# A two-step top-p graph network: who moves the search threshold between the levels

**Profiler page.** The page is one execution under the profiler, slowest core; times in us unless marked ns, Lnnn a source line. Parts: engine busy times, 40 slices in busy tenths (PEclk is TensorE's granted clock), DMA queues, the critical chain, the costliest instruction groups (busy, mean ns, idle before and its releaser), DMA issues.

```text
span 4301.1 us, 47315 instructions
## 1 busy us (share of the span) xinstructions
PE 3043.8 (71%) x13600; PEld 1523.8 (35%) x13650; DVE 3139.2 (73%) x4955; ACT 1776.8 (41%) x2456; POOL 1243.2 (29%) x1437
## 2 busy tenths in 40 slices
PE   4379999999999999654655767555657566755676
PEld 3244444444444444322222323222323232322332
DVE  4588788788878878528787767868677766787672
ACT  3344444444444544233443434343434443444431
POOL 3201000100000100012434544444533445334451
PEclk6689999999999999876877888777878878877788
DMA  4212112212221222140100001000000100001000
GB/s 156 66 42 84 66 69 73 77 64 73 77 73 61 76 75 69 53 157 1 41 24 24 24 33 40 24 24 24 27 30 24 40 24 28 29 27 37 24 25 33
DMA packets 101745, 217.20 MB, mean 50 GB/s; under 512 B 25524, under 2 KB 42164, under 8 KB 94897
## 3 DMA queue, kind: packets, MB, share of 16 engines
q1 hardware_dynamic: 101552, 215.44, 14.7%
HBM read 136.17 MB, written 79.23 MB: 50 GB/s over the span
## 4 chain that ended last, share of the span: by engine, by line
issue 37%; POOLq 21%; PE 19%; DVE 14%; POOL 4%; DMA 1%; another core or an unknown queue 1%; ACT 1%; SPq 1%; DVEq 1%; ACTq 0%
DVE masked L744 7%; POOLq L444 6%; POOLq L413 4%; POOLq L415 2%; PE pZ L1014 2%; PE pL L1049 2%; PE pT L1059 2%; PE pA L1076 2%; PE pA L1077 2%; PE pA L1078 2%; PE pR L1077 2%; PE pR L1078 2%; PE pR L1076 2%; POOL more_cols L436 2%; POOLq L446 2%
## 5 line engine op out<-in xcount | busy, mean ns | idle before, releaser
L744 DVE SCALAR_TENSOR_TENSOR masked<-E,cols 128x3327 bf16<-128x3327 f32 x342 | 1270.2, 3714 | 22.0 <-issue 0.5
L553 ACT ACTIVATE ring<-pT 128x512 f16<-128x512 f32 (+1 forms) x546 | 307.1, 566 | 1071.3 <-PE pT L1059 1071.3
L1059 PE MATMUL pT<-ident,E 128*128 128x128 f32 x1352 | 240.9, 313 | 659.7 <-DVE cols L942 600.3
L1076 PE MATMUL pA<-XA,ring 128*128 128x512 f16 x1352 | 532.6, 394 | 0.0
L1077 PE MATMUL pA<-XA,ring 128*128 128x512 f16 x1352 | 530.2, 392 | 0.0
L1078 PE MATMUL pA<-XA,ring 128*128 128x512 f16 x1352 | 527.1, 390 | 0.0
L1049 PE MATMUL pL<-K,qs 128*128 128x512 bf16 (+1 forms) x1042 | 301.0, 439 | 281.2 <-DMA qs<-q_dram 232.3
L408 POOL TENSOR_TENSOR more_cols<-more_cols 128x1 f32<-128x1 f32 x100 | 186.5, 1865 | 1066.8 <-ACT unread L542 1066.8
L730 DVE TENSOR_SCALAR_CACHE_REDUCE E<-pL 128x512 f32<-128x512 f32 (+1 forms) x364 | 230.5, 653 | 350.3 <-PE pL L1049 346.2
L540 ACT ACTIVATE unread<-E,more_cols 128x3327 uint8<-128x3327 f32 x100 | 307.1, 3071 | 364.5 <-POOL more_cols L422 363.7
L1059 PEld LDWEIGHTS pT<-ident,E 128*128 128x128 f32 x1352 | 189.2, 161 | 747.0 <-issue 528.9
(11 more groups left out here) (176 smaller groups left out, 5031.8 us busy)
## 6 DMA issues: line engine op xcount, KB each, us to landing
AD<-rt_dram SPq DMA_DIRECT2D x26, 1664.0 KB, 6.9
AD<-in_adj_dram SPq DMA_DIRECT2D x25, 1663.5 KB
rt_dram<-ring SPq DMA_DIRECT2D x156, 256.0 KB, 2.0
zt<-h_plus_z SPq DMA_DIRECT2D x52, 256.0 KB, 2.7
h_plus_z<-XN SPq DMA_DIRECT2D x26, 256.0 KB, 2.1
xa_next<-xah SPq DMA_DIRECT2D x26, 256.0 KB, 2.0
h_plus_z<-zt SPq DMA_DIRECT2D x26, 256.0 KB, 2.1
XA<-xa_next SPq DMA_DIRECT2D x2, 3328.0 KB, 20.6
```

Source lines behind the costliest of these rows:

```text
L553: nc.scalar.activation(ring[slot][:, 0:m, 0:P], pT[bank][:, 0:m, :], ACT.Copy).then_inc(hi_made, 1)
L744: nc.vector.scalar_tensor_tensor(out=choice[:, 0:N], in0=E[par][:, 0:N], scalar=c["t"], in1=E[par][:, 0:N], op0=ALU.is_gt, op1=ALU.mult, a ...
L1059: last = nc.tensor.matmul(pT[bank][:, b % GB, :], src[:, b * P:(b + 1) * P], ident[:, :], is_transpose=True, start=(b % GB == 0), stop=Fal ...
L1076: nc.tensor.matmul(acc[:, :], whi, xhi, start=(b == 0), stop=False)
```

**Old kernel.**

| what | value |
|---|---|
| measured time, median | 4305.0 us |
| span of the profiled execution | 4301.1 us |
| PE busy | 3043.8 us (71%) |
| DVE busy | 3139.2 us (73%) |
| ACT busy | 1776.8 us (41%) |
| POOL busy | 1243.2 us (29%) |
| Relu pass, L540, 100 times | 307.1 us, mean 3071 ns |
| Sign pass, L542, 100 times | 307.1 us, mean 3071 ns |
| granted TensorE clock, mean | 0.852 |

**Computes.**

```
h = relu(layernorm(x))                       # x: 3327 x 512
R = (adj + I) / row sums                     # 3327 x 3327
for s in range(2):
    logits = (Xa @ W1) @ W2 @ (Xa @ W3).T    # 3327 x 3327
    # per row: sort the softmax, keep the largest entries until their sum reaches 0.9,
    # and take the softmax over those alone
    A  = top_p_softmax(logits, 0.9)
    Xf = R @ Xf
    Xa = A @ Xa
    Z  = Z + Xf @ U1[s] + Xa @ U2[s]
out = x + layernorm(h + Z) * gamma + beta
```

**Modification.**

`move_t` leaves GpSimd's program. ScalarE works the move out with activations on one column (128x1): half of t and the goal ahead of the two passes, and four one-column operations behind them. Only -t is kept, and VectorE reads its negative. The semaphore `sums_made` goes, and `t_moved` is raised by ScalarE.

```
         def move_t(i, par):                            # GpSimd, removed
-            for k in range(LEVELS):
-                pool.wait_ge(sums_made, (i - 1) * LEVELS + k + 1)
-                nc.gpsimd.tensor_tensor(pool_mass, signs[par], t_of[par], ALU.mult)
...
-                nc.gpsimd.tensor_scalar(minus_t[par], t_of[par], -1.0, 0.0, ALU.mult, ALU.add).then_inc(t_moved, 1)
...
-            move_t(1, 1)
             pool.wait_ge(gb_in, 32)
             with pool.Fori(0, T // 2 - 1) as j:
-                move_t(j * 2 + 2, 0)
                 finish(j * 2)
-                move_t(j * 2 + 3, 1)
                 finish(j * 2 + 1)
...
             def level(i, par, k):                      # ScalarE
+                step_up = ratio(k + 1)
+                mean, spread = (step_up + 1 / step_up) / 2, (step_up - 1 / step_up) / 2
                 if k == 0:
                     act.wait_ge(exp_made, 2 * (T + i + 1))
-                else:
-                    act.wait_ge(t_moved, (i - 1) * LEVELS + k)
+                    nc.scalar.activation(act_goal, S_part[par][0], ACT.Identity, bias=S_part[par][1])
+                nc.scalar.activation(half_t, minus_t[par], ACT.Copy, scale=-0.5)
+                act.drain()
+                if k == 0:
+                    nc.scalar.activation(act_goal, act_goal, ACT.Copy, scale=-P_TOP)
+                    act.drain()
+                nc.scalar.activation(short, half_t, ACT.Identity, bias=act_goal, scale=float(N))
                 nc.scalar.activation(unread[:, :], E[par][:, 0:N], ACT.Relu, bias=minus_t[par], accum_out=above_t[par])
                 act.drain()
-                nc.scalar.activation(unread[:, :], E[par][:, 0:N], ACT.Sign, bias=minus_t[par],
-                                     accum_out=signs[par]).then_inc(sums_made, 1)
+                nc.scalar.activation(unread[:, :], E[par][:, 0:N], ACT.Sign, bias=minus_t[par], accum_out=signs[par])
+                act.drain()
+                nc.scalar.activation(short, signs[par], ACT.Identity, bias=short, scale=half_t)
+                act.drain()
+                nc.scalar.activation(factor, short, ACT.Sign, bias=above_t[par])
+                act.drain()
+                nc.scalar.activation(factor, factor, ACT.Copy, bias=mean, scale=spread)
+                act.drain()
+                nc.scalar.activation(minus_t[par], minus_t[par], ACT.Copy, scale=factor)
+                act.drain().then_inc(t_moved, 1)
...
                     dve.wait_ge(t_moved, i * LEVELS)   # VectorE
-                    nc.vector.tensor_scalar(c["t"], t_of[par], 1.0, None, ALU.mult)
+                    nc.vector.tensor_scalar(c["t"], minus_t[par], -1.0, None, ALU.mult)
```

More of the change, by code:

```diff
@@ L124, in build_top_p_gnn @@
         above_t, signs = [[more_cols[:, 4 + 2 * k + i:5 + 2 * k + i] for i in range(2)] for k in range(2)]
-        t_of, minus_t = [[more_cols[:, 8 + 2 * k + i:9 + 2 * k + i] for i in range(2)] for k in range(2)]
-        pool_goal, pool_mass, pool_up = [more_cols[:, 12 + k:13 + k] for k in range(3)]
+        minus_t = [more_cols[:, 8 + i:9 + i] for i in range(2)]
+        act_goal, half_t, short, factor = [more_cols[:, 10 + k:11 + k] for k in range(4)]
         adj_part = [more_cols[:, 15 + h:16 + h] for h in range(2)]
@@ L154, in build_top_p_gnn @@
         max_made, exp_made, mask_made = sem("max_made"), sem("exp_made"), sem("mask_made")
-        sums_made, t_moved = sem("sums_made"), sem("t_moved")
+        t_moved = sem("t_moved")
         turned, hi_made, hi_taken = sem("turned"), sem("hi_made"), sem("hi_taken")
@@ L401, in _ @@
             tiles(pool, tile0)
-            def move_t(i, par):
-                for k in range(LEVELS):
-                    step_up = ratio(k + 1)
-                    pool.wait_ge(sums_made, (i - 1) * LEVELS + k + 1)
-                    nc.gpsimd.tensor_tensor(pool_mass, signs[par], t_of[par], ALU.mult)
[L409 to L421, removed]
-                    nc.gpsimd.tensor_scalar(minus_t[par], t_of[par], -1.0, 0.0, ALU.mult, ALU.add).then_inc(t_moved, 1)
             def finish(i):
@@ L735, in take_logits @@
                 if s == 1:
-                    nc.vector.memset(t_of[par], BOTTOM * ratio(0))
                     nc.vector.memset(minus_t[par], -BOTTOM * ratio(0))
```

**Forecast.** The prediction took step 1's tile-to-tile loop through GpSimd as the bound. Removing 18 late fourth moves at 10 us each, 180 us, less some 5 us, gave 4130 us, range 4095 to 4180 us.

**Effect.** Change in run time: -4.2%.

The changed kernel takes 4118.94 us (median; 4116.91 to 4127.24) against 4303.76 us before: a ratio of 0.958, with a 95% interval of 0.9567 to 0.9594, or 185 us less.

What follows compares the result with a forecast made beforehand.

Steps and rivals of the forecast that it cites:

- The loop runs through GpSimd: layer norm, query load, logits, exponentials, levels, moves.: Step 1, tile to tile: each closing layer norm gates the next query load and logits, and stands behind GpSimd's fourth move.
- A late fourth move costs about 10 us a tile, 18 times.: Step 1: mask follows mask in 87.6 us instead of 77.6; 18 to 19 late tiles counted, 180 us taken.
- The layer norm follows the mask directly, and the levels get shorter.: Step 1, moves off GpSimd: `finish` follows the mask directly; levels lose GpSimd waits of 4.7 us each, 266.5 us in 57.
- 1.5 to 2 us a level for ScalarE's one-column operations.: ScalarE, each level: about five dependent operations at 0.3 to 0.4 us with drain, against 3.6 to 6.5 us before.
- Less some 5 us where the fourth move still comes late.: Step 1: deduction of some 5 us from the 180 us gain, for fourth moves still late after the change.

**Why the prediction was right.**

The prediction was 4130 us (4095 to 4180), faster, and the kernel takes 4118.9 us. The search for a tile's threshold has four levels of two ScalarE passes, and each level ends in a move of the threshold. **The main cause: in 18 tiles of step 1 VectorE waited for the fourth move, and the closing layer norm stood behind that move on GpSimd; in 17 of these late tiles, through the query load that waits for the layer norm, this delayed the next logits and with them the whole loop by about 10 us a tile.** The eighteenth, which has no logits to follow, lost 8 us by VectorE's wait itself. With both halves of this put back into the changed kernel (levels longer by 2.1 us each on ScalarE, the layer norm waiting for the fourth move) it takes 4308.4 us, 1.0023 of the kernel before.

**"The loop runs through GpSimd: layer norm, query load, logits, exponentials, levels, moves."** Right, and shown. With the query load alone taken out from behind the layer norm, and the moves left on GpSimd and as late as before, the old kernel falls from 4296.4 to 4072.2 us, though VectorE waits 124.6 us for the fourth move in it, as it did before (124.2 us). TensorE's wait for the query falls from 232.3 to 28.4 us in that run, and from 232.3 to 139.0 us by the change.

**"A late fourth move costs about 10 us a tile, 18 times."** Right in size and count: by the change twelve plain late tiles fell from 87.1 to 76.9 us, five with the extra branch of the mask from 110.9 to 100.9, the last by 8.2. That is 181 us; the tiles that were not late did not gain. That the last tile came near the 10 us is luck: no query follows it, and its 8.2 us came by another way, the shorter wait of VectorE. With the query loaded early and the moves late it took 71.9 us, as before (72.0), and with the moves early 63.8.

**"The layer norm follows the mask directly, and the levels get shorter."** Both came true, and the prediction rightly counted one gain of 10 us a late tile; but it gave both as means to it and did not ask what each alone would do. They are two ways to most of the same gain. With the layer norm again behind the fourth move and the levels short, the kernel takes 4151.4 us; with the levels long and the layer norm free, 4154.9 us. Each alone keeps about four fifths of the gain. In the first the fourth move is early enough that waiting for it delays the layer norm's start by only 1.4 us; in the second the layer norm runs while VectorE waits, and takes 13.8 us in place of 26.7.

**"1.5 to 2 us a level for ScalarE's one-column operations."** Right, at the upper end: the four behind the Sign pass and the two ahead of the next Relu pass take 2.0 us together, where GpSimd's move mostly took 3.2 to 6.6 us from pass to pass. The operations take 0.20 to 0.39 us each, and with the drain 0.27 to 0.45 from one start to the next. The four levels took 36.0 us from the exponentials, where the prediction said some 34 and a late tile before took 44.6. In the tiles that were late the fourth move now comes 2.0 to 2.3 us behind the mask, inside the forecast of one to three.

**"Less some 5 us where the fourth move still comes late."** This term was mis-sized: it is zero. VectorE wants the threshold 2.3 us behind the mask, or 5.3 in every other tile, and in no tile of the changed kernel waits for it. The margin is thin: in one tile the start of the move's last operation is at 3260.95 and VectorE takes the result at 3261.57. The late tiles so gained 181 us where the prediction had 175, and some 4 us more were gained ahead of the first mask of step 1; that makes most of the 11 us by which the time lies below the forecast.

**That the freed GpSimd would help VectorE's passes** was a rival that the prediction didn't name. A pass over the 3327 columns takes 3684 ns on average after the change, 3714 ns before, 10 us over all 342 passes. With both halves put back a pass took 3723 ns, though GpSimd made no move, and nothing of the gain was left: the moves on GpSimd are not what slowed the passes.

By the trace of the changed kernel, the query behind the layer norm still holds up the loop: TensorE waits 139.0 us for it in 25 tiles, 5.0 us in the wait that ends at 3290.9, and the layer norm takes 26.7 us where it runs beside VectorE's passes. No run took this wait out of the changed kernel, so what it would give there is open. The old kernel without it is faster than the changed one, 4072.2 against 4118.9 us.

**What to carry to other kernels.**

Follow a late event through the program order of every queue behind it before sizing it: here the wait that the profile showed on VectorE was hidden behind a later one in all late tiles but the last, and the load that a SyncE queue held behind GpSimd's work set the pace. Two changes that shorten the same path must not be summed; put each back alone and then both. A chain of small operations on a busy engine can cost less than handing it to an idle one, if the idle one's operations wait for a third engine (2.0 us a move on ScalarE, mostly 3.2 to 6.6 on GpSimd beside VectorE's passes) or other work is queued behind the chain.

**What the runs showed of the hardware.**

A GpSimd operation on one column took 0.2 to 0.3 us where VectorE was idle and mostly 3.4 to 3.7 us where it met one of VectorE's passes over 3327 columns (3.7 us, two operands in SBUF). The same layer norm so took 13.8 or 26.7 us. A start later by one or two microseconds can cost more than that if it misses the gap ahead of a pass: with the layer norm behind the fourth move it began 1.4 us later in the tile shown, its first operation took 3.57 us in place of 0.19, and it ended 1.7 us later. The Trainium skill (SBUF — State Buffer, section "SBUF: two separate sides") says that VectorE and GpSimd share a pair of ports as an exclusive lock, held for a whole instruction, and that a VectorE operation with two SBUF inputs takes it too, against a GpSimd operation that reads SBUF; the trace agrees, with 3.57 us for an operation that takes 0.19 alone. It holds the other way too: the pass that began at 3279.87, while GpSimd's add of beta ran (3279.35 to 3280.61), took 4.22 us in place of 3.69.

ScalarE's one-column operations took 203 ns with constants only, 294 ns with one per-row operand and 387 ns with two. The Trainium skill (ScalarE: Activation LUTs, section "What ACT_TABLE_LOAD costs") gives 186 ns plus 0.833 ns a column, and about 93 ns for each such operand; the trace agrees within 20 ns.
